# A per-tensor maximum by a TensorE transpose, and both LayerNorm halves of a quantized layer on GpSimd

**Profiler page.** One profiled execution on the slowest core, in us unless ns is written; L12 is line 12 of the kernel. 1 busy time (PEld: TensorE's weight loads), 2 busy tenths in 40 slices (PEclk: granted clock), 3 DMA queues, 4 the chain that ended last, 5 costly groups with the idle time before them and its releaser, 6 DMA issues.

```text
span 2004.2 us, 56214 instructions
## 1 busy us (share of the span) xinstructions
PE 1850.7 (92%) x22560; PEld 1291.6 (64%) x22560; DVE 1754.3 (88%) x3382; ACT 1561.8 (78%) x2439; POOL 1334.6 (67%) x2676
## 2 busy tenths in 40 slices
PE   3899999999999987999999999999999999999678
PEld 2566666666666664677777777777777777776344
DVE  4699999999999987888888988888889888888489
ACT  1699999999999984777777777777777777777489
POOL 2699999999999985466666666666666666665400
PEclk8999999999999999999999999999999999999799
DMA  2333333333333321111111111111111111111045
GB/s 75 94 97 97 96 98 97 99 98 100 97 96 97 97 71 36 43 45 42 42 45 45 45 45 44 45 45 45 43 43 43 45 44 44 43 43 38 10 146 190
DMA packets 273798, 135.62 MB, mean 68 GB/s; under 512 B 173184, under 2 KB 273536, under 8 KB 273536
## 3 DMA queue, kind: packets, MB, share of 16 engines
q1 hardware_dynamic: 273536, 132.03, 25.1%
HBM read 60.63 MB, written 33.55 MB: 47 GB/s over the span
## 4 chain that ended last, share of the span: by engine, by line
PE 36%; DVE 23%; issue 1%; ACT 0%; POOL 0%; POOLq 0%; DVEq 0%
PE bank_max L1013 9%; PE bank_m L1199 7%; DVE bank_max L868 7%; PE bank_o L1022 6%; DVE a_nmax L809 6%; PE bank_m L1179 5%; PE bank_t L1161 2%; DVE X L878 2%; DVE X L956 2%; PE bank_t L1148 2%; PE bank_exp L1008 2%; DVE st_b L882 2%; DVE st_b L884 2%; PE bank_t L1170 1%; DVE U L952 1%; DVE probs L959 1%
## 5 line engine op out<-in xcount | busy, mean ns | idle before, releaser
L559 ACT ACTIVATE probs<-bank_exp 128x1024 f32<-128x1024 f32 x512 | 524.1, 1024 | 303.9 <-PE bank_exp L1008 243.4
L809 DVE TENSOR_REDUCE a_nmax<-bank_max 128x8 f32<-128x1024 f32 x512 | 622.1, 1215 | 71.7 <-PE bank_max L1013 71.4
L1017 PE MATMUL bank_exp<-UM,U 32*128 32x256 f32 x4096 | 558.1, 390 | 3.2 <-ACT bank_exp L617 3.2
L1017 PEld LDWEIGHTS bank_exp<-UM,U 32*128 32x128 f32 x4096 | 359.6, 185 | 5.3 <-ACT bank_exp L617 3.7
L1022 PE MATMUL bank_o<-probs,V 128*17 128x128 f32 x8192 | 300.7, 276 | 44.3 <-ACT probs L559 42.6
L868 DVE CAST bank_max<-mask_b 128x1024 f32<-128x1024 bf16 x256 | 314.3, 1228 | 17.8 <-DVE a_nmax L809 0.5
L1013 PE MATMUL bank_max<-UM 32*128 32x256 f32 x2048 | 290.1, 400 | 13.5 <-DVE bank_max L868 7.7
L1013 PE MATMUL bank_max<-UM,U 32*128 32x256 f32 x2048 | 295.4, 406 | 5.4 <-DVE a_nmax L809 3.2
L1022 PEld LDWEIGHTS bank_o<-probs,V 128*17 128x17 f32 x8192 | 191.5, 97 | 159.4 <-ACT probs L559 74.0
L617 ACT ACTIVATE bank_exp<-sh_T 128x1024 f32<-128x1024 bf16 x256 | 262.5, 1025 | 4.1
L512 POOL TENSOR_SCALAR UM<-U,heads_eo 128x256 f32<-128x256 f32 x128 | 61.4, 480 | 283.6 <-DVE U L902 283.6
(11 more groups left out here) (165 smaller groups left out, 4099.2 us busy)
## 6 DMA issues: line engine op xcount, KB each, us to landing
X<-in_x SPq DMA_DIRECT2D x128, 128.0 KB, 2.3
ctx<-in_ctx SPq DMA_DIRECT2D x128, 128.0 KB, 2.3
out_y<-U SPq DMA_DIRECT2D x128, 128.0 KB, 2.1
ctx<-out_y SPq DMA_DIRECT2D x128, 128.0 KB, 2.2
out_y<-X SPq DMA_DIRECT2D x64, 256.0 KB, 2.1
mask_i<-in_mask_BxSxS_ik SPq DMA_DIRECT2D x128, 64.0 KB, 1.7
sh_T<-sh SPq DMA_TRANSPOSE x256, 2.4
sh_T<-mask_b SPq DMA_TRANSPOSE x128, 2.3
```

Source lines behind the costliest of these rows:

```text
L559: return nc.scalar.activation(a_probs[n], exp_pair[:, :, :, :].rearrange("p i h t -> p (i h) t"), ACT.Exp, scale=SCALE)
L809: return v.tensor_reduce(a_nmax[:, k2, n * H // 2:(n + 1) * H // 2], max_pair[:, :, :, :].rearrange("p i h t -> p (i h) t"), axis=AX.X, op ...
L1017: return mm(exp_pair[:, r % 2, 2 * c:2 * c + 2, :], before[0][32 * r:32 * r + 32, c, :], before[1][32 * r:32 * r + 32, c, :, :], start=Fal ...
```

**Starting point.**

| what | value |
|---|---|
| median of 3 runs | 2011.46 us (2010.91 to 2012.77) |
| the profiled execution's own time | 2006.0 us |
| its span | 2004.2 us |
| busy share of the span | PE 92%, VectorE (DVE) 88%, ScalarE (ACT) 78%, GpSimd (POOL) 67% |
| 1920 to 1960 us, inside the third pass | 40.00 us, of these DVE busy 40.00, ACT 40.00, PE 35.66, POOL 0.00; DMA share 0.56, 190 GB/s |
| 1898 to 1904 us, the end of pass B | 6.00 us, of these DVE busy 1.12, ACT 1.09, PE 0.00, POOL 3.20 |

**Reference program.**

```python
x = x + tanh(g_xattn[0]) * attention(layernorm(x), ctx, ctx)
x = x + tanh(g_ffn[0]) * fp8_ffn(layernorm(x))
x = x + tanh(g_xattn[1]) * masked_attention(layernorm(x), ctx, ctx, mask)
x = x + tanh(g_ffn[1]) * ternary_ffn(layernorm(x))

def ternary_ffn(x):
    xn = (x - mu) * rsqrt(var + EPS) * gamma + beta
    scale = max(max(abs(xn)), 1e-08) / 127.0        # one number for the whole tensor
    xq = round(clip(xn / scale, -127, 127)) * scale
    return einsum('bsi,oi->bso', xq, ternary(weight))
```

**Modification.** The maximum over partitions is no longer taken by GpSimd. VectorE spreads its column of 128 partial maxima over a 128x128 tile, TensorE transposes this into PSUM, and VectorE reduces each row, which leaves the maximum in every partition. In the third pass the first three pairs are normed as before by ScalarE and VectorE; from the fourth pair on GpSimd norms both batches, and TensorE waits for it with one semaphore. The pacing by the ring of four stays.

```diff
+        spread = spare[:, 0:P]
...
@@ gpsimd
-            pool.wait_ge(scale_in, 1)
-            nc.gpsimd.partition_all_reduce(nmax[:, 1:2], nmax[:, 0:1], P, bass.bass_isa.ReduceOp.max)\
-              .then_inc(scale_all, 1)
             pool.drain().then_inc(pass_end, 1)
             pool.wait_ge(pass_end, 5)
+
+            def step_c(i, k, live):
+                if live(3):
+                    if live(-1):
+                        pool.wait_ge(c_Td, i)
+                    for n in range(2):
+                        b = 2 * i + 6 + n
+                        nc.gpsimd.tensor_scalar(c_x[(k + 3) % RING][:, n * D:(n + 1) * D], xs(b), col(rstd4, b),
+                                                col(shift4, b), ALU.mult, ALU.add).then_inc(c_normed_p, 1)
+
+            steps_c(step_c, 0, NB // 2)
...
@@ scalar
-                if live(3):
+                if i < 0:
                     nc.scalar.activation(c_x[(k + 3) % RING][:, 0:D], xs(2 * i + 6), ACT.Identity,
...
@@ vector
-            v.tensor_reduce(nmax[:, 0:1], absmax[:, :], axis=AX.X, op=ALU.max).then_inc(scale_in, 1)
+            mine(v.tensor_reduce(nmax[:, 0:1], absmax[:, :], axis=AX.X, op=ALU.max))
+            settle()
+            v.tensor_copy(spread, nmax[:, 0:1].broadcast_to([P, P])).then_inc(scale_in, 1)
             vec.wait_ge(scale_all, 1)
-
+            mine(v.tensor_reduce(nmax[:, 1:2], bank_t[0][:, 0:P], axis=AX.X, op=ALU.max))
+            settle()
...
-                if live(3):
+                if i < 0:
                     v.tensor_scalar(c_x[(k + 3) % RING][:, D:2 * D], xs(2 * i + 7), col(rstd4, 2 * i + 7),
...
@@ tensor
             both_passes(step_a, step_b)
+            pe.wait_ge(scale_in, 1)
+            nc.tensor.transpose(bank_t[0][:, 0:P], spread, identf[:, :]).then_inc(scale_all, 1)
...
-                    pe.wait_ge(c_normed, i + 3)
+                    if i < 1:
+                        pe.wait_ge(c_normed, i + 3)
+                        pe.wait_ge(c_normed_v, i + 3)
+                    else:
+                        pe.wait_ge(c_normed_p, 2 * i)
                     for n in range(2 * DC):
-                        if n == DC:
-                            pe.wait_ge(c_normed_v, i + 3)
                         last = nc.tensor.transpose(bank_x[s][:, n * P:(n + 1) * P], c_x[s][:, n * P:(n + 1) * P],
```

More of the change, by code:

```diff
@@ L263, in build @@
         c_normed_v = sem("c_normed_v")
+        c_normed_p = sem("c_normed_p")
         c_Td = sem("c_Td")
```

**Outcome.** The edit saved 0.77% of the run time.

The changed kernel takes 1998.20 us (median, 1995.26 to 1999.13); the kernel before, timed beside it on the same chip, takes 2011.78 us (median of four runs). That is 13.6 us less, a ratio of 0.9923 with a 95% interval of 0.9911 to 0.9934: faster, by two thirds of the 20.2 us that were forecast, and inside the range.

What follows compares the result with a forecast made beforehand. The prediction expected GpSimd to bound the third pass at about 1.13 us per pair, with VectorE and ScalarE near 1.0. Savings of 16.5 us there and 3.7 us at the maximum gave 20.2 us, so 1991 us, range 1983 to 2001.

Steps and rivals of the forecast that it cites:

- The border: Between pass B and the third pass: copy, transpose and reduction take 1.7 us instead of 5.44, saving about 3.7 us.
- VectorE can go at 1.00 us without norms: Third pass: VectorE, only rounding and adding, needs 1.00 us per pair instead of 1.40; 24.4 us saved at that pace.
- the pace that GpSimd sets: Third pass: GpSimd's two norms set about 1.13 us per pair, saving 61 x 0.27 = 16.5 us.
- The rival: Third pass: GpSimd and VectorE hinder each other in SBUF, two norms take 1.5 us, 2014 us; no separate chance given.
- slow side: Third pass: two norms at the slower line's 632 ns take 1.26 us per pair, saving 8.5 us; slow end 1999 us.

**Why the prediction was right, and which term was too large.**

The kernel became 13.6 us faster (2011.78 to 1998.20 us), where 20.2 us were forecast. The main cause is that the third pass runs at 1.24 us per pair of batches instead of 1.40, since the norms left ScalarE and VectorE; the rest is the shorter maximum. It did not become more because GpSimd's norms and VectorE's rounding hold each other up: with the rounding cut to two columns a pair took 1.07 us.

- **The border was right.** I reckoned that the chain of copy, transpose and reduction takes 1.7 us in place of 5.44 and saves 3.7 us. The trace has 1.50 us, 3.9 us less. With this part alone the kernel took 2001.58 us against 2006.37 for the kernel before on the same chip, a ratio of 0.9975 (0.9963 to 0.9986), and the third pass kept its 1.40 us per pair.
- **That VectorE can go at 1.00 us without norms was right.** I took this from the pair behind the last norm. With GpSimd's norms cut to one column, the pass ran at 1.00 us per pair with a rounding of 0.41 us, and the kernel took 28.4 us less than before.
- **The step that failed is the pace that GpSimd sets, the largest term of the sum.** I took 1.13 us, from two operations of the same size that took 0.48 us on one line and 0.63 us on another, and treated the two engines as independent bounds of which the slower one wins. The pace is 1.24 us, so 61 pairs save 61 x (1.40 - 1.24) = about 10 us and not 16.5; in the two profiles the third pass, from its first norm to the end of its last addition, became 10.5 us shorter (92.2 to 81.6 us). With the 3.9 us of the border this makes up the 13.6 us to within 1 us.
- **What stands in its place is two costs.** First, a norm that the rounding does not disturb takes 0.55 us here, so two alone make 1.07 us per pair: measured with the rounding cut to two columns, where the kernel took 25.3 us less than before (one run). Second, the rounding collides with the norms: it lasts 0.67 us instead of 0.41, the norm that starts during it 0.72 instead of 0.55. This lifts the pace from 1.07 to 1.24 us, 0.17 us on 61 pairs or about 10 us; the third pass lasted 70.7 us with the cut rounding and 81.6 us with the whole one.
- **The rival had the mechanism.** I named, as the way to a slower kernel, that GpSimd and VectorE hinder each other in SBUF until two norms take 1.5 us. They do hinder each other, but two norms take 1.24 us from start to start, which leaves a gain.
- **The slower of the two prices behind the 1.13 us already held such a wait, and I put it down to traffic.** In the profile of the kernel before, the line with a mean of 0.63 us (L475) took 0.47 to 0.48 us in 13 of its 128 executions and 0.64 to 0.66 us in the other 115. Each of the 115 overlaps one of two VectorE instructions on SBUF (L846 or L850), and none of the 13 does. The excess is 0.17 us, as on the norm. Traffic does not explain a long norm either: with the cut rounding the DMA share was 0.75, against 0.63 in the changed kernel, and the norms were short.
- **That the time lies inside the range of 1983 to 2001 us is partly luck.** Its slow side was two norms at 0.63 us, 1.26 us per pair, which is near 1.24 for a reason that the sum did not contain. The 1.13 us taken equal, by chance, one scaling left alone and one held up (0.48 + 0.65); the norms take 0.55 and 0.72 us instead.
- **It is the kind of instruction, not how busy VectorE is.** When the rounding read its 512 numbers from PSUM, VectorE was busy without a gap, but every norm took 0.55 us. That kernel gained no more in time, because such a rounding takes 0.60 us from start to start by itself and VectorE then sets 1.26 us.

The same instruction of GpSimd in the kernel before, once beside VectorE's L850 and once without it:

```profile
L475 POOL TENSOR_SCALAR V<-ctx,gate x128: 470/649/660, 40.1 to 744.3; 128x256 f32<-128x256 f32 x128
```
```profile
303.20 0.48 DVE L850 TENSOR_TENSOR ff_y<-ff_y,f_bias_bc 128x512 bf16<-128x512 bf16 x1
...
303.38 0.65 POOL L475 TENSOR_SCALAR V<-ctx,gate 128x256 f32<-128x256 f32 x1
...
732.75 0.47 POOL L475 TENSOR_SCALAR V<-ctx,gate 128x256 f32<-128x256 f32 x1
732.80 0.43 DVE L854 BATCH_NORM_STATS2 st6f<-X 128x6 f32<-128x256 f32 x1 [0.63 <-POOL X L473]
```

The Trainium skill, "SBUF — State Buffer", section "Who interferes with whom", says that GpSimd and VectorE share a pair of ports, which VectorE takes in its two-port modes (a `tensor_scalar` from SBUF to SBUF can use one), and that the instruction that comes second is blocked until the first is done. The runs agree in kind: the rounding from SBUF, which starts during a norm, is held up by 0.26 us and in turn holds the next norm by 0.17 us, and with the rounding from PSUM every norm takes 0.55 us. That it is ports for which the two wait is the Trainium skill's account; the runs show the wait and which instructions cause it.

What stays open is why a norm takes 0.55 us undisturbed where a scaling of 256 elements on other lines takes 0.48 us; the norm has two operands that are columns, the scaling one and a constant, and that was not tried alone.

**What to carry to other kernels.**

Before work moves to an idle engine, ask what it shares with the engine that it relieves. When GpSimd's instruction meets one of VectorE's on SBUF, as this rounding, add the wait to the pace of the loop instead of taking the larger of the two busy times. And when one line's durations fall into two groups, as 0.48 and 0.65 us here, look at what ran beside the long ones before its mean is used as a price. A "busy" share of 100% on both engines can be two engines waiting for each other; the length of the same instruction with and without the neighbour tells.

**What the runs showed of the hardware.**

- From the start of the reduction in front of it to its first use, the maximum over 128 partitions took 5.44 us by GpSimd's all-reduce, and 1.50 us by a copy, a TensorE transpose and a second reduction.
- The stores did not hold the pass at 1.00 us per pair, a pace that VectorE sets itself (0.33 + 0.66 us, start to start): there the pass moved 265 GB/s, at a DMA share of 0.79, against 190 GB/s before.
